# A decoder layer on one core: the second layer norm of the late units centered in two f32r parts, its steps dealt into other tiles

## The chip, the cores and the metric

One core of a Trainium2 chip. Its engines are TensorE (PE, matrix products), VectorE (DVE), ScalarE (ACT), GpSimd (POOL) and SyncE (SP, which issues most DMAs). Each has a queue of its own that it works through in order, and they wait for each other on semaphores. The metric is the device time of one execution, in microseconds.

## The reference

x and a context are (8, 128, 256). Three sublayers follow each other, each with a residual and a layer norm:

```python
x = _layernorm(x + _L0_attn_ref(x, ...))    # token mix, k/v/r projections, a recurrence over time, Wo
x = _layernorm(x + _L0_xattn_ref(8, 128, 256, w, u, x, ctx))    # a recurrence (wkv): k = x, v = context
x = _layernorm(x + _L0_ffn_ref(x, ...))     # 32 experts of 96 inner channels, top 8 of a softmax router
def _layernorm(x, axis=-1, eps=1e-05):
    m = jnp.mean(x, axis=axis, keepdims=True)
    v = jnp.var(x, axis=axis, keepdims=True)
    return (x - m) / jnp.sqrt(v + eps)
```

The change concerns the second layer norm: y is the output of the second recurrence, x1 that of the first layer norm, and x2 the norm of x1 + y.

## The kernel before

All is kept with channels on the partitions (2 x 128 channels), tokens along the free axis. The first two sublayers run in four **units** of two sequences (256 tokens) each, the third in two **halves** of 512 tokens. Units 0 and 1 are the first half. They are worked off in a prologue (to about 67 us). Then the experts of the first half begin, as 24 **tiles** (groups of four experts by thirds of their inner channels), and units 2 and 3 are worked off between the steps of those tiles. After tile 23 the same 24 tiles run for the second half, and then the third layer norm.

One tile on the engines:
- PE: `up(0, n)` (gate product), `between(n)`, `down(n - 2)`, `up(1, n)` (up product). f32 values are multiplied as sums of two f32r parts: weights `whi` and `wlo`, activations `x2h` and `x2l`, hidden values `hh` and `hl`. An `up` or a `down` is six matmuls of 512 columns. A matmul of f32 shows as two records in the trace, one of f32r as one.
- ACT: `silu(n)` (L472), `upper_w(n + 2)` (L468, the f32r part of the weights; it waits for `down(n - 2)`), `beside(n)`, `upper_h(n)` (L477). `exp_ln()` (L480) loads another table; the `silu` behind it loads its own again.
- DVE: `weigh(n)` (L845, the gates; waits for `silu`), `early(n)`, `hidden(n)` (L851, waits for `up(1, n)`), `late(n)`, `rest_h(n)` (L857, the rest of the hidden values; waits for `upper_h`; `down(n)` waits for it).
- POOL: `rest_w(n + 2)` (L271, the rest of the weights; waits for `upper_w`).

The order is written out by hand in `between`, `beside`, `early` and `late`. For units 2 and 3 the second layer norm runs so: on PE `add_x1` (L1134) puts x1 through `halfI`, -I/2, in tiles 8 and 9 and `center_y` (L1110 by `through`) puts y (`num2`, the quotient of L803) through the f32 matrix `cen` in tiles 14 and 15. x1 has mean 0 over the channels as it is, so only y has to be centered. `square2` and `variance` (L1146), `first_rstd` on ACT (L436 to L441), `norm2` on DVE (L705, L708, L729), `upper_x2` (L446) and `rest_x2` (L737) then give x2, x2h and x2l. `route(1)` (L1158), `router_a`, `router_b` and `turn_gates(1)` (L1168) make the gates of the second half from x2; PE turns them in tile 21.

In the prologue `set_fall` (L744, L747) makes a ramp over time on DVE, between the mixing of the first half of x and `diff(1)` (L623), which takes the second half. Ahead of tile 0 PE waits for x2h and x2l of units 0 and 1; `turn_gates(0)` comes behind `up(0, 0)` and `up(1, 0)`.

Of the kernel before, what the change touches and what calls it, by code (L numbers as in the profile page):

```python
# [5 lines left out]
P = 128  # L6
# [23 lines left out]
def build(nc, xT, ctxT, wproj, vecs, routerT, experts, eye, out):  # L30
# [4 lines left out]
    with es:  # L35
# [20 lines left out]
        cen = sb("cen", [P, CH, DIM])  # L56
        halfI = sb("halfI", [P, P])
        wmix = sb("wmix", [P, 2, CH, DIM])
        wo = sb("wo", [P, CH, DIM])
# [8 lines left out]
        ew_s, ew_t, ew = sb("ew_s", [P, CH]), sb("ew_t", [P, CH]), sb("ew", [P, CH])  # L68
        ones = sb("ones", [P, STEPS])
        drop = sb("drop", [P, STEPS])  # L70
        fall = sb("fall", [P, CH, STEPS])
        keepw = sb("keepw", [P, SEGS, PAD])

# [47 lines left out]
        wlo = [sb(f"wlo{i}", [P, 3 * DIM], f32r) for i in range(SLOTS)]  # L121
        sg = [sb(f"sg{i}", [P, HT]) for i in range(2)]
        hh = [sb(f"hh{i}", [P, HT], f32r) for i in range(2)]
        hl = [sb(f"hl{i}", [P, HT], f32r) for i in range(2)]
# [17 lines left out]
        def pc(b):  # L142
# [9 lines left out]
        s_wp = [sem(f"wp{i}_in") for i in range(2)]  # L152
        names = """consts pads zeros cen ew fall keepw wo_ps wo dx rmixed silu_r kvmixed k_proj v_proj r_proj
            kept_k kept_v kept_r relu_k e2 e1 e1z e2v num1 den1 rden1 wkv y1 o_proj kept_z x1 xs
            ek ee ekv ev q_scan p_scan den2 num2 lnd rd0 td hd yn z2 x2 x2h x2l
            logits top shifted ex zsum rz probs best marked chosen csum rcs gate gateT_ps gateT near_ps near pick wmix
# [64 lines left out]
        def _(pool):  # L221
            nc.gpsimd.memset(x[:, :, :, 0:1], 0.0).then_inc(s["pads"], 1)
            nc.gpsimd.memset(keepw[:, :, :], 0.0).then_inc(s["pads"], 1)
            nc.gpsimd.memset(ones[:, :], 1.0).then_inc(s["pads"], 1)
            for un in units:
                nc.gpsimd.memset(un.ek[:, :, 0:1], TINY).then_inc(s["pads"], 1)

            def exp_of_w():
# [10 lines left out]
                def affine(out, a, by, plus):  # L239
# [5 lines left out]
                                        ALU.subtract).then_inc(s["ew"], 1)  # L245
                pool.wait_ge(s["ew"], next(done))
                nc.gpsimd.tensor_scalar(ew_s[:, :], vec[:, XW, :], 0.0, -100.0, ALU.min,
                                        ALU.max).then_inc(s["ew"], 1)
# [26 lines left out]
            def shift_x1(u):  # L275
                un = unit(u)
                if u == 0:
                    pool.wait_ge(s["fall"], 2 * CH)
                pool.wait_ge(s["x1"], CH * (u + 1))
                x4 = un.x1[:, :, 1:PAD].rearrange("p (c b) s -> p c b s", c=CH)  # L280
                nc.gpsimd.tensor_tensor(un.xs.rearrange("p c (b s) -> p c b s", s=STEPS), x4,
                                        fall[:, :, :].unsqueeze(2).to_broadcast([P, CH, UNIT_SEQS, STEPS]),
                                        ALU.add).then_inc(s["xs"], 1)
# [53 lines left out]
        def _(act):  # L337
# [76 lines left out]
            def square1(u):  # L414
# [6 lines left out]
                if u >= 2:  # L421
                    for c in range(CH):
                        nc.scalar.activation(un.z[0][:, c, :], op[:, c, :], ACT.Identity,
                                             bias=cbo[:, c:c + 1]).then_inc(s["kept_z"], 1)

            def square2(u):
                un, op = unit(u), pc(bank(u, "o"))
# [103 lines left out]
            def beside(n):  # L531
# [16 lines left out]
                if n == 10:  # L548
                    exp_ln()
                    first_rden2(2)  # L550
                    first_rden2(3)
                if n == 14:
                    square2(2)
                if n == 15:
                    square2(3)
                if n == 16:
                    exp_ln()
                    first_rstd(1, 2)
                    first_rstd(1, 3)
                if n == 17:  # L560
                    upper_x2(2)
                    upper_x2(3)
# [51 lines left out]
        def _(dve):  # L614
# [124 lines left out]

            def set_fall():  # L740
                dve.wait_ge(s["pads"], 5)
                dve.wait_ge(s["ew"], 1)
                for c in range(CH):
                    nc.vector.tensor_scalar(drop[:, :], ones[:, :], xwp[:, c:c + 1], None,  # L744
                                            ALU.mult).then_inc(s["fall"], 1)
                    dve.wait_ge(s["fall"], 2 * c + 1)
                    nc.vector.tensor_tensor_scan(fall[:, c, :], ones[:, :], drop[:, :], 0.0, ALU.mult,  # L747
                                                 ALU.add).then_inc(s["fall"], 1)
                    dve.wait_ge(s["fall"], 2 * c + 2)

            def scan_q(u):
# [48 lines left out]
            def quotient2(u):  # L800
# [3 lines left out]
                                               ALU.mult).then_inc(s["yn"], 1)  # L804

            wide = lambda t_: t_[:, :].unsqueeze(2).to_broadcast([P, TH, EXPERTS])

# [46 lines left out]
            def rest_h(n, i):  # L854
# [3 lines left out]
                                        ALU.subtract).then_inc(s["hl"], 1)  # L858

            nc.vector.memset(avg[:, :], 1.0 / DIM).then_inc(s["consts"], 1)  # L860
            nc.vector.memset(avg4[:, :], 4.0 / DIM).then_inc(s["consts"], 1)
# [21 lines left out]
            mix(0, 1)  # L883
            set_fall()
            diff(1)
# [54 lines left out]
            def early(n):  # L940
# [19 lines left out]
                if n == 14:  # L960
                    num2_newton(3)
                    quotient2(3)
                if n == 17:
                    norm2(2)
                    norm2(3)
                if n == 18:
                    rest_x2(2)
                if n == 19:
                    router_a(1)
                    rest_x2(3)  # L970
                if n == 20:
                    router_b(1)

            def late(n):
# [16 lines left out]
                if n == 13:  # L991
                    rden2_error(3)


# [48 lines left out]
        def _(pe):  # L1043
# [93 lines left out]
            def center_y(u):  # L1137
                pe.wait_ge(s["yn"], u + 1)
                through(bank(u, "o"), cen, lambda k: unit(u).num2[:, k, :], False).then_inc(s["z2"], 1)

# [41 lines left out]
            def up(which, n, j, hf):  # L1182
# [4 lines left out]
                if not isinstance(n, int) or n >= 2:  # L1187
                    pe.wait_ge(need_, n - 1)
                parts = [(k, whi, x_) for k in range(CH) for x_ in (x2h, x2l)]
                parts += [(k, wlo, x2h) for k in range(CH)]  # L1190
                for m, (k, part, x_) in enumerate(parts):
                    a = which * DIM + k * P
                    if part is wlo and which == 0:
                        pe.wait_ge(s["w_lo"], n + 1)
# [50 lines left out]
            def step(n, j, hf, between=None):  # L1245
                up(0, n, j, hf)
                if between:
                    between(n)
                down(n - 2, j - 2, hf)
                up(1, n, j, hf)  # L1250

            def between(n):
# [6 lines left out]
                if n == 5:  # L1259
                    variance(0, 3)  # L1260
                if n == 8:
                    add_x1(2)
                if n == 9:
                    add_x1(3)
                if n == 14:
                    center_y(2)
                if n == 15:
                    variance(1, 2)
                    center_y(3)
                if n == 16:  # L1270
                    variance(1, 3)
                if n == 19:
                    route(1)
                if n == 21:
                    turn_gates(1)


            pe.wait_ge(s["kept_k"], 2 * CH)
            pe.wait_ge(s["x2h"], 2)
            pe.wait_ge(s["x2l"], 2)  # L1280
            up(0, 0, 0, 0)
# [99 lines left out]
```

## Time and profile before

| | us |
|---|---|
| median of 3 runs (lowest to highest) | 328.14 (327.59 to 329.48) |
| the profiled execution | 329.08 |
| its span in the profile | 327.3 |
| PE busy | 288.4 (88%) |
| DVE busy | 213.5 (65%) |
| ACT busy | 174.0 (53%) |
| POOL busy | 119.9 (37%) |
| mean granted clock of PE | 0.968 of full |

The span is the time between the first and the last instruction of the profiled execution. The busy share of an engine is an average over stages: PE is busy nearly all the time in the second half, and has gaps in the prologue and in tiles 8 to 21. All times below are from the start of the span.

### The profile page before, as it was taken

How to read it: one execution, taken by the hardware profiler on the slowest of the kernel's cores; microseconds unless marked ns; L12 is line 12 of the kernel's file. 1: busy time of each engine (PE TensorE's matmuls, PEld its weight loads, DVE VectorE, ACT ScalarE, POOL GpSimd, SP SyncE). 2: the span in 40 equal slices, each digit the busy share in tenths (PEclk: the TensorE clock that was granted, in tenths of full speed). 3: DMA queues.
4: the chain of work that ended last, by engine and by line, in shares of the span. 5: the costliest groups of instructions: out<-in, count | busy, mean ns of one | idle time of the engine just before them, and what ended most of it. 6: DMA issues, size and time to landing. Idle time of an engine off the chain costs nothing.

```text
span 327.3 us, 3884 instructions
## 1 busy us (share of the span) xinstructions
PE 288.4 (88%) x1214; PEld 228.2 (70%) x1214; DVE 213.5 (65%) x339; ACT 174.0 (53%) x286; POOL 119.9 (37%) x103
## 2 busy tenths in 40 slices
PE   2898788989999898878998949999999999999971
PEld 2777566768888675656886638887778788888841
DVE  5999989799824739799529674456536644444443
ACT  1685665463547593843494715444557544444233
POOL 6833240221323565445223424354333544444200
PEclk9999797979999999999999969999999999999997
DMA  6801000104522213131221314733121433333001
GB/s 181 313 0 50 2 1 0 46 2 166 140 91 65 80 48 98 48 96 49 58 89 48 96 51 136 272 96 98 51 93 48 147 97 96 96 92 116 0 3 64
DMA packets 12833, 27.20 MB, mean 83 GB/s; under 512 B 1488, under 2 KB 4176, under 8 KB 12688
## 3 DMA queue, kind: packets, MB, share of 16 engines
q1 hardware_dynamic: 12288, 26.74, 26.0%
q10 hardware_dynamic: 528, 0.24, 0.3%
q8 instruction: 9, 0.15, 0.2%
q14 instruction: 8, 0.07, 0.1%
HBM read 25.80 MB, written 1.18 MB: 82 GB/s over the span
## 4 chain that ended last, share of the span: by engine, by line
PE 57%; DVE 24%; ACT 12%; issue 4%; DMA 1%; POOL 0%; DVEq 0%; ACTq 0%; POOLq 0%; SPq 0%
PE ps L1195 29%; PE ps L1206 15%; PE ps L1110 5%; ACT L472 2%; DVE ps L851 2%; DVE sg L845 2%; PE ps L1146 2%; PE ps L1310 2%; DVE slot L708 2%; ACT hh L477 2%; ACT L480 2%; DVE slot L680 2%; DMA x<-in_xT 1%; DVE slot L756 1%; PE ps L1060 1%
## 5 line engine op out<-in xcount | busy, mean ns | idle before, releaser
L271 POOL TENSOR_TENSOR wlo<-raw,whi 128x768 fp32r<-128x768 f32 x48 | 92.9, 1934 | 163.1 <-ACT whi L468 143.0
L1195 PE MATMUL ps<-x2h,whi 128*128 128x512 f32 x192 | 77.9, 406 | 1.5 <-DVE x2l L737 1.5
L1195 PE MATMUL ps<-x2l,whi 128*128 128x512 f32 x192 | 76.7, 400 | 0.0
L851 DVE TENSOR_TENSOR ps<-ps,sg 128x512 f32<-128x512 f32 x48 | 33.4, 695 | 49.7 <-PE ps L1195 49.5
L477 ACT ACTIVATE hh<-ps 128x512 fp32r<-128x512 f32 x48 | 28.7, 597 | 69.2 <-DVE ps L851 69.2
L1195 PE MATMUL ps<-x2h,wlo 128*128 128x512 f32 x192 | 60.9, 399 | 1.2 <-POOL wlo L271 1.2
L468 ACT ACTIVATE whi<-raw 128x768 fp32r<-128x768 f32 x48 | 40.4, 841 | 32.9 <-PE ps L1206 31.0
L857 DVE TENSOR_TENSOR hl<-ps,hh 128x512 fp32r<-128x512 f32 x48 | 33.0, 688 | 35.0 <-ACT hh L477 34.7
L1206 PE MATMUL ps<-hh,whi 128*128 128x512 f32 x96 | 40.4, 421 | 5.0 <-DVE hl L857 4.9
L1195 PEld LDWEIGHTS ps<-x2h,whi 128*128 128x128 f32 x192 | 36.7, 191 | 10.9 <-issue 2.4
L1195 PEld LDWEIGHTS ps<-x2h,wlo 128*128 128x128 f32 x192 | 36.2, 189 | 10.7 <-POOL wlo L271 2.1
L1195 PEld LDWEIGHTS ps<-x2l,whi 128*128 128x128 f32 x192 | 36.7, 191 | 9.0 <-issue 0.5
L845 DVE TENSOR_TENSOR sg<-ps,gates 128x512 f32<-128x512 f32 x48 | 32.8, 683 | 9.1 <-ACT ps L472 9.1
L1206 PE MATMUL ps<-hl,whi 128*128 128x512 f32 x96 | 38.2, 397 | 0.0
L1206 PE MATMUL ps<-hh,wlo 128*128 128x512 f32 x96 | 38.0, 396 | 0.0
L472 ACT ACTIVATE ps<-ps 128x512 f32<-128x512 f32 x48 | 28.1, 585 | 4.4 <-PE ps L1195 4.3
L1206 PEld LDWEIGHTS ps<-hh,whi 128*128 128x128 f32 x96 | 18.3, 191 | 11.9 <-ACT hh L477 5.2
L1206 PEld LDWEIGHTS ps<-hh,wlo 128*128 128x128 f32 x96 | 18.3, 191 | 4.3
L1206 PEld LDWEIGHTS ps<-hl,whi 128*128 128x128 f32 x96 | 18.3, 191 | 3.7
L1110 PE MATMUL ps<-x,cen 128*128 128x256 f32 x32 | 9.0, 440 | 6.1 <-DMA x<-in_xT 6.1
L680 DVE RECIPROCAL slot<-slot 128x256 f32<-128x256 f32 x8 | 13.8, 1729 | 0.0
L1110 PEld LDWEIGHTS ps<-x,cen 128*128 128x128 f32 x32 | 7.1, 225 | 7.3 <-issue 6.1
(150 smaller groups left out, 361.2 us busy)
## 6 DMA issues: line engine op xcount, KB each, us to landing
raw<-in_experts SPq DMA_DIRECT2D x48, 384.0 KB, 3.1
gates<-gate_rows SPq DMA_DIRECT2D x14, 256.0 KB, 4.7
x<-in_xT SPq DMA_DIRECT2D x4, 256.0 KB, 6.0
ctx<-in_ctxT SPq DMA_DIRECT2D x1, 1024.0 KB, 9.7
wp<-in_wproj SPq DMA_DIRECT2D x1, 768.0 KB, 7.5
out<-dx SPq DMA_DIRECT2D x1, 512.0 KB, 4.0
out<-dx SPq DMA_DIRECT2D x2, 256.0 KB, 2.5
wp<-in_wproj SPq DMA_DIRECT2D x1, 256.0 KB, 6.0
```

The source lines that it names most:

```text
L271: nc.gpsimd.tensor_tensor(wlo[i % SLOTS][:, :], raw[i % 2][:, :], whi[i % SLOTS][:, :].bitcast(f32), ALU.subtract).then_inc(s["w_lo"], 1)
L468: nc.scalar.activation(whi[i % SLOTS][:, :], raw[i % 2][:, :], ACT.Copy).then_inc(s["w_hi"], 1)
L472: nc.scalar.activation(ps[:, 4 + 2 * i, :], ps[:, 4 + 2 * i, :], ACT.Silu).then_inc(s["silu"], 1)
L477: nc.scalar.activation(hh[i][:, :], ps[:, 5 + 2 * i, :], ACT.Copy).then_inc(s["hh"], 1)
L480: act.preload_act_table_set("natural_log_exp_and_others")
L680: nc.vector.reciprocal(un.den1[:, c, :], un.den1[:, c, :]).then_inc(s["rden1"], 1)
L845: nc.vector.tensor_tensor(sg[j % 2][:, :], ps[:, 4 + 2 * (j % 2), :], gates[:, hf, j, :], ALU.mult).then_inc(s["sw"], 1)
L851: nc.vector.tensor_tensor(ps[:, 5 + 2 * i, :], ps[:, 5 + 2 * i, :], sg[i][:, :], ALU.mult).then_inc(s["h"], 1)
L857: nc.vector.tensor_tensor(hl[i][:, :], ps[:, 5 + 2 * i, :], hh[i][:, :].bitcast(f32), ALU.subtract).then_inc(s["hl"], 1)
L1110: last = mm(pc(b)[:, mo, :], weights[:, k, mo * P:(mo + 1) * P], src(k), start=(first and mo == 0 and k == 0), stop=(not first and mo == C ...
L1195: last = mm(ps[:, 4 + 2 * i + which, :], part[w_][:, a:a + P], x_[:, k, hf * HT:(hf + 1) * HT], start=(m == 0), stop=(m == len(parts) - 1))
L1206: last = mm(ps[:, 2 * hf + mo, :], w__[w_][:, a:a + P], h_[i][:, :], start=False, stop=last_one and w__ is wlo)
```

## The change

DVE no longer computes `fall` with two scans; it makes a ramp 1, 2, ... once at the start, and POOL multiplies it by the two factors. `up(0, 0)` and `up(1, 0)` take x2l last, and only there wait for it. For units 2 and 3 `add_x1` goes from PE (tiles 8 and 9) to DVE (late in tiles 13 and 14), where it adds x1 to y in `num2`; ACT rounds the sum to f32r into x2h (`upper_sum2`), DVE puts the rest into x2l (`rest_sum2`), and `center_y` is eight f32r matmuls of 256 columns through `cenr`, an f32r copy of `cen` (its entries are exact in f32r), behind `down` in tiles 15 and 16. The steps behind it move by one tile: `square2`, `variance`, `first_rstd`, `norm2` (now in `late(17)`), `upper_x2`; `rest_x2` goes from tiles 18 and 19 to 19 and 21. `turn_gates(1)` stands behind `down(19)` instead of ahead of it. Semaphores were added for the new steps.

```diff
@@ tiles
+        cenr = sb("cenr", [P, CH, DIM], f32r)
-        ones = sb("ones", [P, STEPS])
-        drop = sb("drop", [P, STEPS])
         fall = sb("fall", [P, CH, STEPS])
+        ones = fall[:, 0, :]
+        ramp = sg[0][:, 0:STEPS]
@@ POOL
-            nc.gpsimd.memset(ones[:, :], 1.0).then_inc(s["pads"], 1)
...
+                pool.wait_ge(s["ramp"], 2)
+                for c in range(CH):
+                    nc.gpsimd.tensor_scalar(fall[:, c, :], ramp, xwp[:, c:c + 1], 0.0, ALU.mult,
+                                            ALU.add).then_inc(s["fall"], 1)
@@ ACT
+            def keep_cen():
+                nc.scalar.activation(cenr[:, :, :], cen[:, :, :], ACT.Copy).then_inc(s["cenr"], 1)
+
+            def upper_sum2(u):
+                act.wait_ge(s["sum2"], u - 1)
+                nc.scalar.activation(x2h[:, :, u * UT:(u + 1) * UT], unit(u).num2,
+                                     ACT.Copy).then_inc(s["sum2h"], 1)
...
+                if n == 11:
+                    keep_cen()
                 if n == 14:
+                    upper_sum2(2)
+                if n == 15:
                     square2(2)
-                if n == 15:
+                    upper_sum2(3)
+                if n == 16:
                     square2(3)
-                if n == 16:
+                if n == 17:
                     exp_ln()
                     first_rstd(1, 2)
                     first_rstd(1, 3)
-                if n == 17:
+                if n == 18:
                     upper_x2(2)
                     upper_x2(3)
@@ DVE
-            def set_fall():
...
+            def add_x1(u):
+                un = unit(u)
+                dve.wait_ge(s["yn"], u + 1)
+                nc.vector.tensor_tensor(seg(un.num2), seg(un.num2), un.x1[:, :, 1:PAD],
+                                        ALU.add).then_inc(s["sum2"], 1)
+
+            def rest_sum2(u):
+                dve.wait_ge(s["sum2h"], u - 1)
+                at = slice(u * UT, (u + 1) * UT)
+                nc.vector.tensor_tensor(x2l[:, :, at], unit(u).num2, x2h[:, :, at].bitcast(f32),
+                                        ALU.subtract).then_inc(s["sum2l"], 1)
...
+            nc.vector.memset(ones, 1.0).then_inc(s["ramp"], 1)
+            dve.wait_ge(s["ramp"], 1)
+            nc.vector.tensor_tensor_scan(ramp, ones, ones, 0.0, ALU.mult,
+                                         ALU.add).then_inc(s["ramp"], 1)
...
             mix(0, 1)
-            set_fall()
             diff(1)
@@ DVE, early(n)
-                if n == 17:
-                    norm2(2)
-                    norm2(3)
-                if n == 18:
-                    rest_x2(2)
+                if n == 15:
+                    rest_sum2(2)
+                if n == 16:
+                    rest_sum2(3)
                 if n == 19:
                     router_a(1)
-                    rest_x2(3)
+                    rest_x2(2)
                 if n == 20:
                     router_b(1)
+                if n == 21:
+                    rest_x2(3)
@@ DVE, late(n)
                 if n == 13:
                     rden2_error(3)
+                    add_x1(2)
+                if n == 14:
+                    add_x1(3)
+                if n == 17:
+                    norm2(2)
+                    norm2(3)
@@ PE
             def center_y(u):
-                pe.wait_ge(s["yn"], u + 1)
-                through(bank(u, "o"), cen, lambda k: unit(u).num2[:, k, :], False).then_inc(s["z2"], 1)
+                if u < 2:
+                    pe.wait_ge(s["yn"], u + 1)
+                    through(bank(u, "o"), cen, lambda k: unit(u).num2[:, k, :], False).then_inc(s["z2"], 1)
+                else:
+                    pe.wait_ge(s["cenr"], 1)
+                    pe.wait_ge(s["kept_z"], CH * (u - 1))
+                    pe.wait_ge(s["sum2h"], u - 1)
+                    pe.wait_ge(s["sum2l"], u - 1)
+                    for mo in range(CH):
+                        for k in range(CH):
+                            for part in (x2h, x2l):
+                                last = mm(pc(bank(u, "o"))[:, mo, :], cenr[:, k, mo * P:(mo + 1) * P],
+                                          part[:, k, u * UT:(u + 1) * UT], start=(part is x2h and mo + k == 0),
+                                          stop=(part is x2l and mo + k == 2))
+                    last.then_inc(s["z2"], 1)
@@ PE, up(which, n, j, hf)
-                parts = [(k, whi, x_) for k in range(CH) for x_ in (x2h, x2l)]
-                parts += [(k, wlo, x2h) for k in range(CH)]
+                if isinstance(n, int) and n == 0:
+                    parts = [(k, w__, x2h) for w__ in (whi, wlo) for k in range(CH)]
+                    parts += [(k, whi, x2l) for k in range(CH)]
+                else:
+                    parts = [(k, whi, x_) for k in range(CH) for x_ in (x2h, x2l)]
+                    parts += [(k, wlo, x2h) for k in range(CH)]
                 for m, (k, part, x_) in enumerate(parts):
                     a = which * DIM + k * P
+                    if isinstance(n, int) and n == 0 and x_ is x2l:
+                        pe.wait_ge(s["x2l"], 2)
@@ PE, step and between
                 down(n - 2, j - 2, hf)
+                if between and n in (15, 16):
+                    center_y(n - 13)
+                if between and n == 21:
+                    turn_gates(1)
                 up(1, n, j, hf)
...
-                if n == 8:
-                    add_x1(2)
-                if n == 9:
-                    add_x1(3)
-                if n == 14:
-                    center_y(2)
-                if n == 15:
+                if n == 16:
                     variance(1, 2)
-                    center_y(3)
-                if n == 16:
+                if n == 17:
                     variance(1, 3)
                 if n == 19:
                     route(1)
-                if n == 21:
-                    turn_gates(1)
...
-            pe.wait_ge(s["x2l"], 2)
             up(0, 0, 0, 0)
```

## Rows read from the trace of the kernel before

**Rows 1.** The chain that ended last: start us, us, engine, tile, line, records.
```profile
82.49 1.73 PE ps L1110 x8
84.22 1.39 PE ps L1206 x6
85.61 2.79 PE ps L1195 x12
88.40 0.86 PE ps L1146 x4
```

**Rows 2.** Windows: length, busy PE, PEld, DVE, ACT, POOL, PE clock, DMA share, GB/s.
```profile
67.40:70.70 3.30, 3.30 (x9) 2.56 (x10) 3.09 (x19) 3.28 (x6) 1.83 (x1) 0.50 0.00 0
71.00:112.60 41.60, 41.60 (x184) 33.66 (x183) 27.63 (x40) 21.51 (x38) 12.27 (x7) 1.00 0.31 97
...
190.30:193.00 2.70, 0.00 (x0) 0.00 (x0) 2.53 (x18) 0.00 (x0) 0.23 (x1) 0.50 0.44 145
193.10:197.00 3.90, 3.90 (x12) 3.04 (x13) 1.80 (x3) 1.33 (x3) 0.00 (x0) 0.50 0.02 4
```

**Rows 3.** Timeline of DVE: start us, us, engine, line, operation, out<-in, count.
```profile
10.19 0.28 DVE L744 TENSOR_SCALAR drop<-ones,xwp 128x128 f32<-128x128 f32 x1
...
11.78 1.22 DVE L623 TENSOR_TENSOR dx<-x 128x1024 f32<-128x1024 f32 x1
```

**Rows 4.** Timeline of the DMA issues on SP: the last transfer of x.
```profile
3.42 0.99 SPq L187 DMA_DIRECT2D x<-in_xT  x1
```

**Rows 5.** Tile x, that one issue alone: from its start to its landing.
```profile
DMA to landing us min/median/max: 8.3/8.3/8.3
```

**Rows 6.** Timeline of PE ahead of tile 0; in brackets idle time before, and releaser.
```profile
64.76 0.97 PE L1158 MATMUL ps<-rw,x 128*128 128x32 f32 x8
67.24 0.67 PE L1195 MATMUL ps<-x2h,whi 128*128 128x512 f32 x1 [1.51 <-DVE x2l L737]
...
71.66 0.60 PE L1168 MATMUL ps<-ident,probs 128*32 128x128 f32 x4
```

**Rows 7.** Timeline of DVE in the same stretch.
```profile
66.30 0.68 DVE L737 TENSOR_TENSOR x2l<-x,x2h 128x512 fp32r<-128x512 f32 x1
...
70.81 0.29 DVE L837 TENSOR_TENSOR probs<-probs,csum 128x128 f32<-128x128 f32 x1
```

**Rows 8.** Timeline of PE in tiles 8 and 14.
```profile
114.74 0.48 PE L1206 MATMUL ps<-hh,whi 128*128 128x512 f32 x1 [1.11 <-DVE hl L857]
...
148.14 1.99 PE L1110 MATMUL ps<-slot,cen 128*128 128x256 f32 x8 [1.41 <-DVE slot L803]
```

**Rows 9.** Timeline of DVE in tiles 13 to 15.
```profile
147.41 0.68 DVE L803 SCALAR_TENSOR_TENSOR slot<-slot,slot 128x512 f32<-128x512 f32 x1
...
153.50 2.20 DVE L803 SCALAR_TENSOR_TENSOR slot<-slot,slot 128x512 f32<-128x512 f32 x1
155.62 0.69 DVE L851 TENSOR_TENSOR ps<-ps,sg 128x512 f32<-128x512 f32 x1
...
157.58 0.68 DVE L845 TENSOR_TENSOR sg<-ps,gates 128x512 f32<-128x512 f32 x1
```

**Rows 10.** Timeline of POOL in tiles 13 and 14.
```profile
147.49 2.27 POOL L271 TENSOR_TENSOR wlo<-raw,whi 128x768 fp32r<-128x768 f32 x1 [3.71 <-ACT whi L468]
152.86 2.29 POOL L271 TENSOR_TENSOR wlo<-raw,whi 128x768 fp32r<-128x768 f32 x1 [3.11 <-ACT whi L468]
```

**Rows 11.** Timeline of ACT in tiles 16 to 18.
```profile
164.26 0.85 ACT L468 ACTIVATE whi<-raw 128x768 fp32r<-128x768 f32 x1 [1.73 <-PE ps L1206]
165.12 1.28 ACT L480 ACT_TABLE_LOAD   x1
...
168.96 0.58 ACT L477 ACTIVATE hh<-ps 128x512 fp32r<-128x512 f32 x1
...
177.79 0.59 ACT L472 ACTIVATE ps<-ps 128x512 f32<-128x512 f32 x1
```

**Rows 12.** Timeline of PE in tile 21.
```profile
193.06 1.04 PE L1168 MATMUL ps<-ident,probs 128*32 128x128 f32 x4 [5.69 <-DVE probs L837]
```

More of the change, by code:

```diff
@@ L152, in build @@
         s_wp = [sem(f"wp{i}_in") for i in range(2)]
-        names = """consts pads zeros cen ew fall keepw wo_ps wo dx rmixed silu_r kvmixed k_proj v_proj r_proj
+        names = """consts pads zeros cen ew ramp fall keepw wo_ps wo dx rmixed silu_r kvmixed k_proj v_proj r_proj
             kept_k kept_v kept_r relu_k e2 e1 e1z e2v num1 den1 rden1 wkv y1 o_proj kept_z x1 xs
-            ek ee ekv ev q_scan p_scan den2 num2 lnd rd0 td hd yn z2 x2 x2h x2l
+            ek ee ekv ev q_scan p_scan den2 num2 lnd rd0 td hd yn sum2 sum2h sum2l cenr z2 x2 x2h x2l
             logits top shifted ex zsum rz probs best marked chosen csum rcs gate gateT_ps gateT near_ps near pick wmix
@@ L277, in shift_x1 @@
                 if u == 0:
-                    pool.wait_ge(s["fall"], 2 * CH)
+                    pool.wait_ge(s["fall"], CH)
                 pool.wait_ge(s["x1"], CH * (u + 1))
@@ L738, in rest_x2 @@
                                         ALU.subtract).then_inc(s["x2l"], 1)
-            def set_fall():
[L741 to L749, printed above, removed]
             def scan_q(u):
```

## The prediction

> **What bounds the kernel now.** I read the profile in this order: the chain of work that ended last, the busy time and the granted clock by stretch, then the timeline of each engine at the places that the diff touches. The chain gives the prices on TensorE (PE) at its higher clock level, 2.4 GHz: six 512-column f32r matmuls (a `down`, or one `up` of six) take 1.39 us, twelve take 2.79, a `through` of four f32 256-column matmuls (eight records) 1.73, and two such matmuls (a `variance`, and likewise `add_x1` on PE, which has the same shape) 0.86 [rows 1]. From 71.0 to 112.6 us PE never idles, so there PE is the bound [rows 2]. Between tile 8 and tile 21 it isn't: `down` waits there for `rest_h`, `center_y` for VectorE's (DVE's) quotient, and the worst wait is `turn_gates(1)`, 5.69 us for the gates [rows 8, 12]. Behind that wait PE is the bound again up to the tail. So what is taken off PE between tiles 8 and 21 is worth something only where no other engine is late, and what counts is the time at which tile 22 starts.
>
> **The start: `set_fall` leaves DVE.** It spans 10.19 to 11.78 us, 1.59 us of DVE right on the chain [rows 3]. But the next operation, `diff(1)`, needs the second half of x, whose last transfer was issued at 3.42 us and landed 8.3 us later, at 11.72 [rows 4, 5]. The landing comes 0.06 us before `diff(1)` starts, so DVE will now wait where it computed. Value: 0.0 us. Bounds: nothing, and the full 1.6 us gained if the transfer came early. The new ramp (a memset and one scan of 128 columns) falls into time where DVE waits for the first loads, and the two POOL instructions that replace the scans delay `keepw` by a microsecond or two, a tile first read some 20 us later: both nothing. If that cover were gone, they would cost their 1 to 2 us.
>
> **`up(0,0)` with x2l last.** PE ended the router's matmuls at 65.7 and waited 1.51 us for `rest_x2(1)` [rows 6], which ran 66.30 to 66.98 [rows 7]. Now four matmuls go ahead and x2l is there when they are done, so PE starts about 1.4 us earlier. Next comes `turn_gates(0)`, which needs the gates; they are ready at 71.10 [rows 7] on an engine that this doesn't move. Before, PE reached it at about 71.7 [rows 6]; so at most 0.65 us comes out, and PE gets a new gap before it. Here the clock matters: after the 1.51 us gap the granted clock was 0.50 of full for the next stretch, that is 1.2 GHz [rows 2]. If the clock stays high through the two `up`, PE is done by 69 and waits over 2 us; a drop behind that gap would fall on the `up(0,1)` and the near gates, and by the walk tile 2 would then start 0.7 us later than now. Bounds -0.65 and +0.7; I take 0.0, between them, as rows speak for each.
>
> **Tiles 8 and 9: `add_x1` leaves PE.** 0.86 us each, but behind each PE waits for `rest_h` anyway, 1.11 us at 114.74 [rows 8] and less a tile on. The wait grows by what is removed: 0. Its cover is the table loads and the norm on ScalarE (ACT) and DVE; on the path this would have been worth 1.7 us. `keep_cen` (one ACT copy of 512 columns, about 0.6 us) stands ahead of a wait of ACT for DVE in tile 11, so 0; at most 0.6.
>
> **Tiles 13 to 15: the centering moves.** Before, PE waited 1.41 us at 148.14 for the quotient of unit 2 [rows 8]. Without that, `down(12)` runs at 147.0, `up(1,14)` and `up(0,15)` follow at 1.40 us each, and PE is through at 151.2. `add_x1(2)` on DVE (0.60 us in a row of such operations) stands before `rest_h(13)`, which so ends at 152.8 where it ended at 152.2. `down(13)` runs 152.85 to 154.25. Then PE stands at `center_y(2)`, which needs `rest_sum2(2)`, and that stands behind `weigh(15)` in DVE's queue. `weigh(15)` began at 157.58 [rows 9], which is set by DVE and ACT, not by PE: quotient, `hidden(14)`, `upper_h(14)`, `silu(15)`. The quotient of unit 3 took 2.20 us instead of 0.68 at 153.50 while POOL's `rest_w` ran from 152.86 [rows 9, 10]. An operation whose inputs both lie in SBUF was held until POOL's ended. With 0.60 us more ahead it is `num2_newton(3)` that meets POOL's operation in progress; held until 155.3, then the quotient: `hidden(14)` starts at 155.9 against 155.62 [rows 9], +0.3. `add_x1(3)` fits into DVE's wait for `upper_h(14)`. So `rest_sum2(2)` ends at about 159.2. PE has then waited 5.0 us, in place of the 1.41; queued behind the waiting instruction are `up(1,15)`, for which DVE's `hidden(15)` waits, and `up(0,16)`. What was won by taking the centering off tile 14 is given back here.
>
> The Trainium skill (SBUF — State Buffer, "Who interferes with whom") says that a DVE instruction with two SBUF inputs contends with a GpSimd instruction that reads SBUF, and that the order of issue decides who blocks. By that rule, the trace agrees: 2.20 against 0.68 us; and the same rule speaks against this change, since `add_x1`, `rest_sum2` and `rest_x2` are all such instructions (rival B).
>
> The price of the new centering: no row shows an f32r matmul of 256 columns. A weight load with next to no columns behind it takes 0.97 us for eight records [rows 6], 0.12 each, and an f32 record of 256 columns 1.73/8 = 0.22. Eight matmuls cost 0.97 to 1.73 us; I take 0.97, as half of a 512-column matmul (0.23) comes to 0.12 too. After 159.2: centering 0.97, `up(1,15)` 1.40, `up(0,16)` 1.40, `variance` 0.86, `down(14)` 1.39, centering 0.97, `up(1,16)` 1.40, `up(0,17)` 1.40, `variance` 0.86, `down(15)` 1.39: PE ends this at 171.3. ACT can then do what it did from 164.26 on [rows 11], one tile later: `upper_w` 0.85, table load 1.28, both `first_rstd` 2.56, `upper_h` 0.60, table load 1.28. `silu(18)` starts at 178.0; it started at 177.79 [rows 11]. So on full clock the whole rearrangement comes to +0.2 us.
>
> **The clock in tile 15.** After 5.69 us of idling the rows show 0.50 both in the gap and over 193.1 to 197.0 [rows 2]; even the 1.51 us gap was followed by 3.3 us of it [rows 2, 6]. A gap of 5.0 us will bring the same. For 3.4 to 4.0 us of work at half rate 1.7 to 2.0 are lost; the drop could start early and be partly spent in the gap. Bounds 0 and 2.5; I take 1.7. PE is the late engine from there to `down(15)`, so this is on the path: +1.7.
>
> **Tiles 18 to 20.** `rest_x2(2)` leaves tile 18 and the two `upper_x2` enter it on ACT; between `silu(18)` and `hidden(19)` that makes 6.8 us against 6.9, so -0.2 with rounding. `rest_x2(2)` now meets POOL's operation in tile 19 as `rest_x2(3)` did. Starting 0.03 us before it instead of after would give up to 1.2 us; I take none.
>
> **Tile 21: `turn_gates(1)` after `down(19)`.** `down(19)` goes into the gap (which is 3.0 us long then, as PE comes later and does 1.39 us in it). What follows the gates at the gates' time is shorter by one `down`: -1.4 us. At the lower clock that `down` took nearly twice as long behind the gates, but the slow stretch then falls on the `up` behind it, so 1.4 stands; if the shorter gap left the clock high, another 1.75 us would be saved. `rest_x2(3)` in tile 21 stands ahead of `hidden(21)`, 0.6 to 2 us, under an `up(1,21)` that ends later: 0.
>
> **Sum.** 0.0 + 0.0 + 0.0 + 0.2 + 1.7 - 0.2 - 1.4 = +0.3 us. On the profiled execution: span 327.3 to 327.6 us, its time 329.08 to 329.4. The median of the runs shown is 328.14, 0.94 below the profiled one; the same difference gives 328.4 us.
>
> **Rivals.**
> A, the clock doesn't drop in tile 15, or the drop is spent in the gap. For it: the gaps of 1.11 and 1.41 us had none behind them [rows 8], and in the 5.69 us gap part of the low stretch lay inside the gap [rows 2]. Against: the gaps of 1.51 and 5.69 us both had one. Then the sum is -1.4: 326.7 us. If the clock also stays up at tile 21, -3.15: 325.0 us. The same side is reached by `rest_x2(2)` going ahead of POOL (-1.2).
> B, POOL goes first in tile 15. `rest_sum2(2)` is the instruction behind `weigh(15)`; POOL's `rest_w(17)` starts 0.08 us behind it, if all goes as in tile 13, where the DVE instruction at 147.41 took 0.68 and POOL's at 147.49 took 2.27 [rows 9, 10]. If POOL is first, `rest_sum2(2)` ends 1.8 us later, and PE, already waiting, moves by that: 328.4 + 1.8 = 330.2 us, slower. It decides from a shift of a tenth of a microsecond of DVE against ACT. The Trainium skill's rule on the order of issue (the section named above) would make this the outcome whenever POOL is the first.
> C, the change does what it says: PE is the bound in tiles 14 to 17 after all and `rest_sum2` comes in time. Then two times 0.86 + 1.73 - 0.97 = 3.2 us and the 1.4 come out: 323.5 us. Against it speaks that `weigh(15)` hangs on no PE work of its own tile.
> D, the start goes the other way (+0.7) and the low clock in tile 15 costs 2.5 instead of 1.7: 329.9 us.
>
> **Numbers.** Half a per cent, 1.6 us, is about what a measurement of this kernel can tell from no change. Forecast 0.42, A 0.27, B 0.13, C 0.06, D 0.12. Within half a per cent lie the forecast and a part of A and D. Faster by over 1.6 us: most of A with a second gain, and C, 0.32. Slower: B, and D with anything more, 0.23. That leaves 0.45 for the same. The range 325.4 to 330.8 takes in A with both clocks kept nearly, B and D, and leaves out C and the sums of several mishaps.
>
> **What would show it.** DVE waiting for the DMA of x until about 11.7 us: right on `set_fall`; `diff(1)` at 10.3: wrong. A wait of PE of 4 to 6 us for `rest_sum2` in `center_y(2)` with the granted clock at 0.50 behind it: right; one under 2 us makes the forecast wrong on the fast side. The wait at `turn_gates(1)` near 3 us. The eight matmuls of a centering within 1 us at the high clock. An operation of DVE stretched to 2 us at `rest_sum2(2)` is rival B.

## The result, and the profile after

The changed kernel takes 325.89 us (median of 6 runs, 324.82 to 327.18) against 328.15 before: ratio 0.9929, interval 0.9902 to 0.9957, so 2.3 us faster. The profiled execution took 327.18 us, its span is 325.3 us (before 329.08 and 327.3), so the profile shows 2.0 of the 2.3 us. The forecast was 328.4 us and no difference that can be told: the time lies in the range, on the side that I had given 0.32. Executions that are over 1.5 per cent slower than the fastest of their kernel are left out of the ratios: none here, and in the experiments one of the changed kernel, three of the kernel with only the order of `up(0,0)` and one of the kernel before.

| start of | before, us | after, us | difference |
|---|---|---|---|
| `diff(1)`, DVE L623 / L640 | 11.78 | 12.12 | +0.34 |
| tile 2, `up(0,2)` | 80.94 | 80.44 | -0.50 |
| `hidden(14)`, DVE L851 / L869 | 155.62 | 155.41 | -0.21 |
| `silu(18)`, ACT L472 / L484 | 177.79 | 180.55 | +2.76 |
| `turn_gates(1)`, PE L1168 / L1209 | 193.06 | 194.30 | +1.24 |
| `down(20)`, PE L1206 / L1253 | 199.52 | 197.54 | -1.98 |

From `down(20)` on PE has no gap until the tail in either kernel, so the last line is the result. The table shows a loss of 3.0 us in the middle, most of it given back in two steps, and a gain only in tile 21.

The waits of PE after, in us: total, times, longest.

```profile
PE ps L1253 <- DVE hl L875: 8.3, 9, 2.0
...
PE ps L1177 <- DVE x2l L821: 4.8, 1, 4.8
PE ps L1209 <- DVE probs L855: 3.9, 2, 2.1
```

L1177 is the new `center_y`: one wait of 4.8 us, where the old one was 1.41 [rows 8]. The waits for `hl` hold what `add_x1` left behind. The 5.69 us at `turn_gates(1)` [rows 12] are gone; L1209 has two waits, 2.07 us in the prologue (the longest, shown as 2.1) and 1.80 at the second half's gates.

The start, DVE (compare [rows 3]) and PE (compare [rows 6]), in time order.

```profile
12.12 1.23 DVE L640 TENSOR_TENSOR dx<-x 128x1024 f32<-128x1024 f32 x1 [1.41 <-DMA x<-in_xT]
```
```profile
65.51 0.72 PE L1242 MATMUL ps<-x2h,whi 128*128 128x512 f32 x2
...
71.18 0.60 PE L1209 MATMUL ps<-ident,probs 128*32 128x128 f32 x4 [2.07 <-DVE probs L855]
```

DVE now waits for the transfer of x where it computed `fall`. PE starts `up(0,0)` at 65.51 instead of 67.24 and stands at the gates instead.

Windows of the kernel after (columns as in [rows 2]), the granted clock third from the end: `up(0,0)`, `up(1,0)` and the wait for the first gates, what follows that wait, the wait at `center_y(2)` and what follows it, tiles 16 to 21, the wait at `turn_gates(1)` and what follows it.

```profile
65.70:70.90 5.20, 3.13 (x12) 1.88 (x11) 4.92 (x24) 4.51 (x9) 1.82 (x1) 1.00 0.00 0
71.20:74.50 3.30, 3.30 (x16) 2.54 (x17) 2.99 (x5) 0.96 (x3) 0.00 (x0) 1.00 0.10 24
154.10:158.60 4.50, 0.00 (x0) 0.00 (x0) 4.39 (x7) 1.84 (x3) 0.67 (x2) 0.95 0.30 87
158.80:164.90 6.10, 6.10 (x18) 5.14 (x19) 0.73 (x2) 2.20 (x4) 1.53 (x1) 0.50 0.21 64
165.00:192.00 27.00, 27.00 (x130) 22.18 (x129) 15.88 (x28) 18.99 (x29) 9.75 (x5) 1.00 0.19 59
192.00:194.20 2.20, 0.50 (x3) 0.07 (x1) 2.06 (x17) 0.00 (x0) 0.00 (x0) 1.00 0.59 176
194.40:198.00 3.60, 3.60 (x18) 2.95 (x18) 2.94 (x5) 2.31 (x4) 1.20 (x1) 1.00 0.00 0
```

The granted clock is the point. Behind the 4.8 us wait PE works 6.1 us at 0.50 of full, 1.2 GHz. Behind the 2.07 and the 1.80 us waits it stays at 1.00, while before it was 0.50 behind the waits of 1.51 and 5.69 us [rows 2, 6, 12].

The chain of the kernel after from `rest_sum2(2)` to tile 22 (columns as in [rows 1]).

```profile
158.05 0.61 DVE x2l L821
158.79 2.04 PE ps L1177 x8
160.84 4.72 PE ps L1242 x12
165.56 0.86 PE ps L1187 x4
166.43 1.38 PE ps L1253 x6
167.81 1.02 PE ps L1177 x8
168.83 2.79 PE ps L1242 x12
171.62 0.86 PE ps L1187 x4
172.48 1.37 PE ps L1253 x6
...
194.30 0.61 PE ps L1209 x4
194.91 2.79 PE ps L1242 x12
197.71 1.36 PE ps L1253 x6
```

The first centering and the twelve matmuls behind it take 2.04 + 4.72 = 6.76 us, the second ones 1.02 + 2.79 = 3.81: the low clock costs 2.95 us in this execution. Behind the gates twelve matmuls at full clock (2.79) are all that stands before `down(20)`; before, there were eighteen, the first seven of them slow: 6.5 us from the start of `turn_gates(1)` to that of `down(20)`, against 3.2 now.

### The profile page after: what moved, and what is told of

The parts are those of the page before. It is cut to its first block, busy times and chain, and to the rows that moved or that the text cites. A ratio compares the mean times of both kernels' runs of the same rounds, so it can differ in the third digit from the quotient of the medians.

```text
span 325.3 us, 3874 instructions
## 1 busy us (share of the span) xinstructions
PE 283.9 (87%) x1206; PEld 224.1 (69%) x1206; DVE 211.6 (65%) x341; ACT 174.9 (54%) x289; POOL 121.3 (37%) x104
## 4 chain that ended last, share of the span: by engine, by line
PE 56%; DVE 24%; ACT 10%; issue 5%; DMA 3%; SPq 1%; POOL 0%; DVEq 0%; ACTq 0%; POOLq 0%
PE ps L1242 31%; PE ps L1253 15%; PE ps L1138 4%; DMA x<-in_xT 3%; DVE slot L697 2%; PE ps L1351 2%; ACT L484 2%; DVE ps L869 1%; PE ps L1187 1%; DVE slot L762 1%; ACT L492 1%; ACT hh L489 1%; DVE sg L863 1%; ACT ps L484 1%; DVE slot L803 1%
## 5 line engine op out<-in xcount | busy, mean ns | idle before, releaser
L869 DVE TENSOR_TENSOR ps<-ps,sg 128x512 f32<-128x512 f32 x48 | 33.4, 695 | 49.9 <-PE ps L1242 49.5
L1253 PE MATMUL ps<-hh,whi 128*128 128x512 f32 x96 | 39.7, 414 | 8.3 <-DVE hl L875 8.3
L1253 PE MATMUL ps<-hl,whi 128*128 128x512 f32 x96 | 37.7, 393 | 0.0
L1253 PE MATMUL ps<-hh,wlo 128*128 128x512 f32 x96 | 37.5, 391 | 0.0
L484 ACT ACTIVATE ps<-ps 128x512 f32<-128x512 f32 x48 | 28.1, 585 | 5.2 <-PE ps L1242 5.1
L1253 PEld LDWEIGHTS ps<-hh,whi 128*128 128x128 f32 x96 | 18.0, 188 | 15.9 <-ACT hh L489 7.0
L1253 PEld LDWEIGHTS ps<-hh,wlo 128*128 128x128 f32 x96 | 18.0, 188 | 4.1
L1253 PEld LDWEIGHTS ps<-hl,whi 128*128 128x128 f32 x96 | 18.1, 188 | 3.6
```

The costliest lines, as they stand in the source:

```text
L484: nc.scalar.activation(ps[:, 4 + 2 * i, :], ps[:, 4 + 2 * i, :], ACT.Silu).then_inc(s["silu"], 1)
L869: nc.vector.tensor_tensor(ps[:, 5 + 2 * i, :], ps[:, 5 + 2 * i, :], sg[i][:, :], ALU.mult).then_inc(s["h"], 1)
L1253: last = mm(ps[:, 2 * hf + mo, :], w__[w_][:, a:a + P], h_[i][:, :], start=False, stop=last_one and w__ is wlo)
```

## The experiments

My theory after the result: the gain comes from `turn_gates(1)` behind `down(19)`, with a gap short enough that the clock stays up, and from 0.5 us at the start; the rearranged centering costs 3 us by the clock, and gives about as much back. The rival: the gain is the work taken off PE by the centering in f32r. Ratios are to the kernel before on the same chip; an interval is plus or minus 0.2 to 0.5 per cent, some 0.7 to 1.5 us.

**Only `turn_gates(1)` moved**, on the kernel before.

```diff
                 down(n - 2, j - 2, hf)
+                if between and n == 21:
+                    turn_gates(1)
                 up(1, n, j, hf)
...
-                if n == 21:
-                    turn_gates(1)
```

> The kernel before with one change: turn_gates(1) stands behind down(19). Theory: down(19), 1.39 us, leaves the path behind the gates for the gap ahead of them, so tile 22 starts 1.4 us earlier; the gap of PE shrinks from 5.7 to about 4.3 us and the granted clock behind it is still 0.50, so the time is 1.4 us under before, 326.7 us (down to 325.0 if the clock stays up). Rival, all of the gain comes from the centering moved off PE: no change, 328.1 us.

Measured: ratio 0.9960 (0.9936 to 0.9984), -1.3 us. Its timeline of PE:

```profile
194.70 1.03 PE L1168 MATMUL ps<-ident,probs 128*32 128x128 f32 x4 [4.31 <-DVE probs L837]
195.39 0.77 PE L1195 MATMUL ps<-x2h,whi 128*128 128x512 f32 x1
195.96 0.63 PE L1195 MATMUL ps<-x2l,whi 128*128 128x512 f32 x1
```

The gap is 4.31 us, and the matmuls behind it come 0.43 to 0.57 us apart instead of 0.23: the low clock. The 1.4 us of the forecast's tile 21 hold, and the rival of no change falls, as the interval leaves out 1.

**All but the centering**: the changed kernel with the late units' second norm as before. The edit is the whole of the parts of the diff on `cenr`, `keep_cen`, `upper_sum2`, `add_x1`, `rest_sum2`, `center_y` and the tile numbers, taken back.

> The changed kernel with the late units' add_x1, center_y, square2, variance, first_rstd, norm2, upper_x2 and rest_x2 as in the kernel before; the ramp, the order of up(0,0) and turn_gates(1) stay changed. Theory: the rearranged centering costs about as much by the low clock in tiles 15 and 16 (3.0 us) as it gives back in tiles 18 to 21, so this kernel is within 1 us of the changed one, 325.5 to 327 us: 0.5 us from the start and 1.4 to 3.1 from tile 21. Rival, the centering in f32r parts is the gain: within 0.7 us of before, 327.5 us or more.

Measured: 0.9926 (0.9903 to 0.9950), the ratio of the changed kernel. So the centering and its new places bring nothing in sum that these runs can tell, to about 1.2 us either way; the rival, 327.5 us or more, falls. Here the gap at `turn_gates(1)` was 2.79 us, and the clock did fall behind it. That the gap is not 4.31 us as with `turn_gates(1)` moved alone comes from a low clock in tile 18 of this execution (0.50 from about 179.1 to 182.5 us, behind a wait of 1.38 us ahead of `route(1)`): PE came 1.5 us later to the gates and so waited less.

```profile
192.90 1.04 PE L1163 MATMUL ps<-ident,probs 128*32 128x128 f32 x4 [2.79 <-DVE probs L829]
193.58 0.78 PE L1196 MATMUL ps<-x2h,whi 128*128 128x512 f32 x1
```

**`turn_gates(1)` back in its place**, on the changed kernel.

```diff
-                if between and n == 21:
-                    turn_gates(1)
                 up(1, n, j, hf)
...
+                if n == 21:
+                    turn_gates(1)
```

> The changed kernel with turn_gates(1) ahead of down(19) as before. Theory: down(19) comes behind the gates again, 1.4 us more, and the gap of PE ahead of the gates grows from 1.8 to 3.2 us, behind which the clock falls: another 1.7 us. 327.3 to 329 us. Rival, where turn_gates stands doesn't matter: 325.9 us.

Measured: 1.0026 (0.9991 to 1.0061), 329.23 us. Without this one step the change is no gain that can be told: 0.97 per cent, 3.2 us (plus or minus some 1.5), hang on it. In the traces it is 2.9: from the start of `turn_gates(1)` to that of `down(20)` it takes 6.18 us here and 3.24 in the changed kernel, 1.4 of the difference for `down(19)` and 1.5 for the clock. The gap is 3.15 us; most of it and the stretch behind it, in its windows:

```profile
190.40:193.30 2.90, 0.00 (x0) 0.00 (x0) 2.73 (x17) 0.00 (x0) 0.54 (x1) 1.00 0.42 119
193.50:196.80 3.30, 3.30 (x10) 2.59 (x11) 2.41 (x4) 1.09 (x2) 0.00 (x0) 0.50 0.03 7
```

**The gap filled**, on the changed kernel: sixteen matmuls of zeros ahead of `center_y(2)` (`sums(0)` makes two).

```diff
+                if between and n == 15:
+                    for _ in range(8):
+                        sums(0, start=False, stop=False)
                 if between and n in (15, 16):
                     center_y(n - 13)
```

> The changed kernel with sixteen more matmuls of zeros (512 columns, added to the accumulators of the first half, so the result is the same) between down(13) and center_y(2), where PE idles 4.8 us: 3.7 us of work at 2.4 GHz. Theory, the low clock behind this gap is on the path and costs 3.0 us: the centering and the two up behind it run at full clock, center_y(2) starts when it did, down(15) ends 3.0 us earlier, and the time falls by 1.5 to 3 us, to 323 to 324.5. Rival, DVE and ACT set the time there anyway: 325.9 us, no change, though the clock is up.

Measured: 0.9863 (0.9815 to 0.9912), 323.87 us, 0.66 per cent or 2.2 us under the changed kernel (plus or minus 0.56 per cent, with both intervals taken together, so just clear of 0; the same step below, on one chip, gives 0.67 plus or minus 0.27). The chain:

```profile
158.29 1.18 PE ps L1177 x8
159.47 2.79 PE ps L1242 x12
```
```profile
158.30:164.50 6.20, 6.20 (x31) 5.13 (x32) 2.59 (x4) 2.79 (x5) 1.54 (x1) 1.00 0.20 63
```

`center_y(2)` starts as it did (0.50 earlier, as all of this run before it), and the stretch takes 3.97 us instead of 6.76, at a granted clock of 1.00. Work that computes nothing makes the kernel faster, and the clock is what differs in the stretch behind it; the rival that DVE and ACT set this stretch falls.

**The changed kernel again**, as a control for the next three.

> The changed kernel, unaltered, beside the three that follow, on the same chip. Every theory: 0.993 of the time before. In its trace the granted clock is 0.50 behind the gap at center_y(2), and rest_x2(2) and POOL's rest_w(21) start within 0.1 us of each other.

Measured: 0.9919 (0.9892 to 0.9946). DVE and POOL in tile 19 start at 184.49 and 184.50 us; in the first trace of the changed kernel it was 185.16 and 185.17. The low clock behind the wait of 4.80 us at `center_y(2)` cost 1.95 us here (2.04 + 3.75 us against 1.05 + 2.79), one less than in the first trace.

**The meeting of DVE and POOL in tile 19 lost.**

```diff
                     router_a(1)
+                    for i in range(4):
+                        nc.vector.memset(pause[:, 16 * i:16 * (i + 1)], 0.0)
                     rest_x2(2)
```

`pause` is a tile that nothing else uses.

> The changed kernel with four memsets of 16 columns on DVE, some 0.2 us, ahead of rest_x2(2) in tile 19. Theory: in the changed kernel rest_x2(2) starts 0.01 us ahead of POOL's rest_w(21) and runs 0.68 us; started 0.2 us later it is held until POOL is done, 1.9 to 2.0 us long, so hidden(19) and with it the gates come 1.3 us later; PE's wait at turn_gates(1) grows from 1.8 to about 3.1 us, and the clock may fall behind it. Time 1.3 us over the changed kernel, up to 3 with the clock. Rival, the order of the two doesn't matter: 0.2 us over at the most.

Measured: 0.9973 (0.9945 to 1.0000), 0.54 per cent or 1.8 us over the control, plus or minus some 1.3: the rival of at most 0.2 us lies outside. `rest_x2(2)`, and POOL's `rest_w(21)`, in the control and then here, with the wait for the gates:

```profile
184.49 0.68 DVE L754 TENSOR_TENSOR x2l<-x,x2h 128x512 fp32r<-128x512 f32 x1
```
```profile
184.50 2.39 POOL L275 TENSOR_TENSOR wlo<-raw,whi 128x768 fp32r<-128x768 f32 x1 [1.38 <-ACT whi L480]
```
```profile
184.08 2.30 DVE L755 TENSOR_TENSOR x2l<-x,x2h 128x512 fp32r<-128x512 f32 x1
```
```profile
183.99 1.85 POOL L276 TENSOR_TENSOR wlo<-raw,whi 128x768 fp32r<-128x768 f32 x1 [1.38 <-ACT whi L481]
```
```profile
194.69 1.03 PE L1212 MATMUL ps<-ident,probs 128*32 128x128 f32 x4 [3.38 <-DVE probs L856]
```

One of the two runs undisturbed and the other is held: DVE 0.68 and POOL 2.39, or DVE 2.30 and POOL 1.85. Here the wait at `turn_gates(1)` was 3.38 us, with the low clock behind it. The memsets moved DVE's recorded start from 0.01 us ahead of POOL's to 0.09 us behind it, 0.1 us and not 0.2. The profiled execution took 329.96 us, the twelve lie between 325.88 and 330.67, so one trace doesn't say how often both losses came. The kernel before lost this meeting, with POOL 0.44 us ahead:

```profile
182.81 1.96 DVE L737 TENSOR_TENSOR x2l<-x,x2h 128x512 fp32r<-128x512 f32 x1
```
```profile
182.37 1.85 POOL L271 TENSOR_TENSOR wlo<-raw,whi 128x768 fp32r<-128x768 f32 x1 [0.84 <-ACT whi L468]
```

In the seven traces that have the new centering and no memsets, `rest_x2(2)` took 0.68 us each time, so the changed kernel wins this meeting regularly.

**`center_y` behind `up`**, where `up(1,15)` fills a part of the gap.

```diff
-                if between and n in (15, 16):
-                    center_y(n - 13)
...
                 up(1, n, j, hf)
+                if between and n in (15, 16):
+                    center_y(n - 13)
```

> The changed kernel with center_y(2) and center_y(3) behind up(1,15) and up(1,16) instead of ahead of them. Theory: up(1,15) needs nothing of the centering and goes into the gap; the gap falls from 4.8 to 3.4 us, hidden(15) comes early, down(15) ends 1.4 us earlier at the same clock: 1.4 us under the changed kernel, 0.989 of before. The clock still falls behind a gap of 3.4 us. Rival, DVE and ACT set that stretch: the same as the changed kernel.

Measured: 0.9875 (0.9855 to 0.9894), 324.76 us, 1.4 us under the control. The wait is 3.42 us, and the centering behind it still runs at the low clock: its matmuls come 0.21 us apart and not 0.12. In tile 19 DVE's operation is recorded at 182.54 and POOL's at 182.52 us, and POOL is the one held (2.40 us); the same in the trace with `turn_gates(1)` back (184.37 and 184.35). At this distance the recorded starts don't tell who wins.

```profile
159.05 0.55 PE L1177 MATMUL ps<-x2h,cenr 128*128 128x256 f32 x1 [3.42 <-DVE x2l L821]
159.40 0.41 PE L1177 MATMUL ps<-x2l,cenr 128*128 128x256 f32 x1
```

**The same with twelve matmuls of zeros behind `up(1,15)`.**

```diff
                 up(1, n, j, hf)
+                if between and n == 15:
+                    for _ in range(6):
+                        sums(0, start=False, stop=False)
                 if between and n in (15, 16):
                     center_y(n - 13)
```

> As center_later, with twelve matmuls of zeros (2.8 us, added to the accumulators, result unchanged) behind up(1,15). Theory: both gains add, the 3.0 us of the clock and the 1.4 of up(1,15), so 4 us under the changed kernel, 0.981 of before. Rival, another engine takes over once PE is early: no better than the filler alone, 0.986 of before.

Measured: 0.9808 (0.9789 to 0.9826), 322.42 us, 3.6 us under the control, and 0.67 per cent or 2.2 us under the kernel above it, which lacks only the zeros. Both gains add. With the next one, not told from it, this is the fastest kernel of the study, 6.3 us under before.

**Zeros in tile 8 too.** Its wait for `hl(6)` grew to 2.0 us with `add_x1(2)` gone, and the granted clock fell behind it in five of the seven traces that have this wait (1.96 to 1.99 us).

```diff
                 if between:
                     between(n)
+                if between and n == 8:
+                    for _ in range(3):
+                        sums(0, start=False, stop=False)
```

> The kernel with center_y behind up and twelve matmuls of zeros in tile 15, and six more matmuls of zeros (1.4 us) in tile 8, where the wait of PE for hl(6) grew to 2.0 us when add_x1(2) left, and where its trace shows the granted clock at 0.50 for 3.4 us from 113.4. Theory: DVE and ACT set tiles 6 to 13, so the low clock there costs nothing: 0.981 of before again, though the clock stays up. Rival, it costs 1.7 us: 0.976.

Measured: 0.9812 (0.9789 to 0.9834), no difference to the 0.9808 of the kernel above, and the rival's 0.976 is excluded. Its window in tile 8, and then the one of the kernel above, without the zeros:

```profile
113.00:116.00 3.00, 2.52 (x11) 2.14 (x12) 1.62 (x3) 2.97 (x5) 1.98 (x2) 1.00 0.02 6
```
```profile
113.40:116.70 3.30, 3.30 (x10) 2.52 (x9) 0.77 (x2) 3.28 (x6) 3.02 (x3) 0.50 0.12 13
```

The low clock costs nothing that can be told here, where PE isn't the late engine.

**Only the ramp**, on the kernel before (the diff's parts on `ones`, `ramp`, `fall`, `set_fall`).

> The kernel before with set_fall replaced by the ramp and POOL's two multiplications. Theory: DVE waits 1.4 to 1.6 us for the last transfer of x, and diff(1) starts with its landing as before: time within 0.3 us of before. Rival, DVE is the bound of the prologue: 1.6 us faster, 0.995 of before.

Measured: 0.9989 (0.9971 to 1.0007), -0.4 us and not told from 0; 1.6 us are excluded. In its trace:

```profile
12.13 1.23 DVE L626 TENSOR_TENSOR dx<-x 128x1024 f32<-128x1024 f32 x1 [0.98 <-DMA x<-in_xT]
```

**Only the order of `up(0,0)`**, on the kernel before (`up` and the wait ahead of tile 0, as in the diff).

> The kernel before with x2l taken last in up(0,0) and up(1,0). Theory: PE starts 1.4 us earlier and waits about 2 us for the gates instead; turn_gates(0) comes 0.5 to 0.65 us earlier where the clock is up behind that wait, and tile 2 starts as much earlier: time 0.998 of before, not told from it by the runs alone; the trace shows the start of tile 2. Rival, the clock falls behind the wait: 0.7 us slower. Rival, nothing: the gates set it.

Measured: 0.9996 (0.9974 to 1.0017), -0.1 us. Both 0.6 us faster and nothing fit; 0.7 us slower is just outside. The profiled execution took 333.55 us, 4.6 above the median; its granted clock was still 1.00 in the wait of 2.08 us for the gates and 0.50 from 72.5 to 82.0 us, so its start of tile 2 can't be compared. What the order does is seen ahead of the gates. In all ten traces that have it, this one included, `turn_gates(0)` starts 6.49 to 6.58 us after the router's matmuls (`turn_gates(0)` at 71.18 and the router at 64.62 in the changed kernel's), though in four of them the clock fell to 0.50 while the two `up` ran and the wait was 0.54 to 0.64 us instead of 2.07; in the three traces with the old order it is 6.72, 6.90 and 7.82 us. So the gates set this start whatever the clock does, and tile 2 starts 0.50 us earlier in the changed kernel's trace.

## Why the prediction was right and wrong

By its own steps, in the profiled execution where nothing else is said:

- The start. `set_fall`: right, DVE waits for x, and the landing of this execution, 0.34 us later, moved `diff(1)` with it. `up(0,0)`: PE came 1.7 us earlier and waited 2.07 us for the gates. I set 0.0 between -0.65 and +0.7, it was -0.50, near the lower bound. The clock stayed at 1.00 here, but four other traces show the same start of `turn_gates(0)` with the low clock ahead of it, so the term wasn't the toss-up that I made of it. The runs of the two start steps alone, -0.4 and -0.1 us, don't tell 0.5 us from nothing.
- Tiles 8 and 9: right, 0; the tile 8 experiment shows that even the low clock there is free.
- Tiles 13 to 15: right in each part. `num2_newton(3)` was the instruction held by POOL, `hidden(14)` lost 0.29 us (0.3 forecast), `rest_sum2(2)` ended at 158.65, 0.55 us before the forecast's 159.2 (0.5 of it from the start), and PE waited 4.8 us (5.0 forecast). The centering takes 1.02 us at full clock (0.97 forecast). Rival B, POOL first at `rest_sum2(2)`, didn't happen: DVE took 0.68 us at 157.97, POOL 2.28 at 158.05, the 0.08 us apart that the rows of tile 13 gave.
- The clock in tile 15: mechanism right, size 0.5 us too low, and beyond my bound in this execution. I took 1.7 us (bounds 0 and 2.5); it cost 2.95 here, and 2.2 in the medians of the kernels with and without the zeros. Here the low stretch fell whole into the work: 6.1 us of it behind the wait, where I had carried over 3.4 to 4.0 us from the waits before. The size varies from one execution to the next: 1.95 us in the control, and 1.7 both with `turn_gates(1)` back (1.96 + 3.56 = 5.52 us against 3.84) and with the memsets.
- Tiles 18 to 20: wrong, and the first step that failed: a term set at none. I wrote that going ahead of POOL "would give up to 1.2 us; I take none". `rest_x2(2)` did go ahead and took 0.68 us, where `rest_x2(3)` had taken 1.96: 1.28 us. With the forecast's own 0.2 that is what came back: `silu(18)` was 2.76 us late and the gates only 1.24, so 1.5 us against 0.2 forecast. The memsets, which make DVE lose, take 1.8 us of time away again.
- Tile 21: the second step that failed. The -1.4 us were right, and the run of this step alone measures them, -1.3. But I held the gap for 3.0 us and the clock for low behind it. PE came 5.1 us later to the gates, 1.4 of it for `down(19)` and 3.7 of lateness, and the gates only 1.24, so the gap was 1.80 us, and the clock stayed up, here and in all five other traces with a gap of 1.77 to 1.82 us there; so -3.2 us from the gates to `down(20)`, the size of the -3.15 of rival A's second case. The two steps are coupled: the memsets, which take away what DVE won in tile 19, bring a gap of 3.38 us with the low clock behind it. I had priced them one by one.

The sum by the trace: -0.50 + 0.29 for the start and POOL's hold, 2.95 for the clock, -1.5 and -3.2 for the two failed steps, make -1.96, against -1.98 in the table. My sum had +0.3. Rival A had the result (325.0 to 326.7), mostly for a wrong reason: its first condition, no low clock in tile 15, didn't hold, and its other two, `rest_x2(2)` ahead of POOL and the clock up at tile 21, did. That 325.89 us lies in the range, with a forecast of no change, is the range's width and not the forecast's merit. Not shown is how the 2.3 us of the medians divide: the parts come from one execution each, and those that runs measured have intervals of about 1 us. Of the open points that the forecast set at one end, two, the meeting in tile 19 and the clock in tile 21, were set at the expensive one.

## What to carry to other kernels

Work taken off an engine in a stretch that it doesn't bound comes back as a longer wait, and on PE a wait has a second price, the clock behind it; so look at what stands queued behind a wait and fill the wait with it, as `down(19)` ahead of the gates and `up(1,15)` ahead of the centering do. Where the work behind the wait is on the path, zeros that keep PE busy can pay (2.2 us here); where it isn't, as in tile 8, they don't. Two operations of DVE and POOL that start within 0.1 us of each other deserve a look: four small memsets in front, which moved DVE by 0.1 us, cost 1.8.

## What the runs showed of the hardware

- The granted clock behind a wait of PE, place by place over all the traces. At `turn_gates(1)` it stayed at 1.00 behind waits of 1.77 to 1.82 us (six traces). In tile 8, behind waits of 1.96 to 1.99 us, it stayed up in two traces and fell to 0.50 in five, and the changed kernel did both. Ahead of `route(1)` waits of 1.36 to 1.38 us had 1.00 behind them in three traces and 0.50 in two. The waits of 2.79 us and more at `turn_gates(1)` and `center_y(2)` (up to 5.70) had 0.50 behind them every time. So the length of a wait alone doesn't decide between 1.4 and 2.1 us.
- An f32r matmul of 256 columns takes 0.12 us at 2.4 GHz, half of one of 512 (0.23), and 0.21 at 1.2 GHz, with a weight load for each: the loads add nothing to these times.
- The hold between DVE and POOL turns with less than 0.1 us: DVE ran undisturbed with its recorded start from 0.08 us ahead of POOL's to 0.02 behind it, and was held at 0.09 behind. The Trainium skill (SBUF — State Buffer, "Who interferes with whom") says that issue order decides who blocks; the four rows of tile 19 agree, in both directions, as far as recorded starts tell the order of issue: in two traces POOL's was 0.02 us ahead and POOL was held.
